# Rotary embedding in an attention stage: the sine product moves from VectorE to ScalarE and GpSimd

**Profiler page.** One profiled execution on the slowest core, in us unless ns is written; L12 is line 12 of the kernel. 1 busy time (PEld: TensorE's weight loads), 2 busy tenths in 40 slices (PEclk: granted clock), 3 DMA queues, 4 the chain that ended last, 5 costly groups with the idle time before them and its releaser, 6 DMA issues. The chain is left out here.

```text
span 1336.9 us, 20906 instructions
## 1 busy us (share of the span) xinstructions
PE 1209.8 (90%) x6200; PEld 855.2 (64%) x6201; DVE 581.8 (44%) x1282; ACT 553.5 (41%) x1002; POOL 405.9 (30%) x441
## 2 busy tenths in 40 slices
PE   4798999999999998969987868899999999899995
PEld 3475444444444437857875656688877888688884
DVE  3326777787787744444611325322232222322221
ACT  3463777677677662333211324222232222322221
POOL 7231243333333321110345621222322232232231
PEclk9755999999999998989998988999999999999997
DMA  4720111121121204322383466533344333533332
GB/s 149 19 64 24 42 48 43 39 51 47 33 56 40 64 1 166 111 87 48 47 135 41 28 153 220 138 54 62 58 100 93 63 56 54 141 57 53 63 58 29
DMA packets 66469, 94.77 MB, mean 71 GB/s; under 512 B 25367, under 2 KB 25623, under 8 KB 66277
## 3 DMA queue, kind: packets, MB, share of 16 engines
q1 hardware_dynamic: 47652, 56.59, 16.5%
q0 software_dynamic: 16448, 33.18, 15.8%
q10 hardware_dynamic: 2304, 4.20, 1.6%
HBM read 49.62 MB, written 27.37 MB: 58 GB/s over the span
## 5 line engine op out<-in xcount | busy, mean ns | idle before, releaser
L46 PE MATMUL e_ps_y<-W,e_hh 128*128 (+1 forms) x560 | 189.2, 420 | 21.6 <-DVE e_hl L1636 16.7
L46 PE MATMUL e_ps_g<-W,e_xh 128*128 (+1 forms) x560 | 185.6, 413 | 14.0 <-DVE W L901 10.7
L46 PE MATMUL e_ps_u<-W,e_xh 128*128 (+1 forms) x560 | 172.4, 389 | 0.0
L1445 POOL DMA_INDIRECT v<-xn,e_pairs x54 | 62.5, 1157 | 318.9 <-issue 240.9
L723 PEld LDWEIGHTS b_sc_t<-W 97*128 97x128 f32 x384 | 68.9, 191 | 137.6 <-ACT b_e L795 81.5
L723 PE MATMUL b_sc_t<-W 97*128 97x512 f32 (+3 forms) x384 | 146.1, 410 | 7.8 <-ACT b_e L795 4.4
L795 ACT ACTIVATE b_e<-b_sc_t 128x512 f32<-128x512 f32 (+3 forms) x256 | 119.6, 486 | 71.6 <-PE b_sc_t L723 69.0
L1636 DVE TENSOR_TENSOR e_hl<-e_ps_h,e_hh 128x512 fp32r<-128x512 f32 x70 | 48.4, 691 | 229.7 <-ACT e_hh L1599 229.7
L1631 DVE TENSOR_TENSOR v<-e_ps_u,v 128x512 f32<-128x512 f32 x70 | 48.3, 690 | 223.1 <-PE e_ps_u L46 223.0
L46 PEld LDWEIGHTS e_ps_y<-W,e_hh 128*128 128x128 f32 x560 | 105.8, 199 | 43.7 <-issue 24.1
L836 DVE CUSTOM_DVE_ANT_0 b_ring<-b_ring,mask_q 128x128 f32<-128x128 f32 (+3 forms) x256 | 119.0, 516 | 32.7 <-PE b_ring L703 31.6
(11 more groups left out here) (207 smaller groups left out, 1922.9 us busy)
## 6 DMA issues: line engine op xcount, KB each, us to landing
stage<-in_w SPq DMA_DIRECT2D x14, 1024.0 KB, 10.9
W<-W SPq DMA_DIRECT2D x128, 64.0 KB, 2.0
W<-b_lo SPq DMA_DIRECT2D x128, 64.0 KB, 2.0
stage<-in_wg SPq DMA_DIRECT2D x7, 1024.0 KB, 10.3
out<-c_h SPq DMA_DIRECT2D x16, 256.0 KB, 2.1
xn<-c_xn SPq DMA_DIRECT2D x16, 256.0 KB, 2.0
v<-xn ACTq DMA_DIRECT2D x16, 256.0 KB, 5.1
out<-v POOLq DMA_DIRECT2D x16, 256.0 KB, 8.1
```

What stands on the lines that cost most here:

```text
L46: last = pe.matmul(out, l, r, start=(i == 0), stop=(i == len(terms) - 1))
L1445: pool.indirect_dma_start(out=x[:, a.u, :], out_offset=None, in_=t["xn"], in_offset=bass.IndirectOffsetOnAxis(ap=pairs[:, a.r, 0:1], axis= ...
```

**Old kernel.**

- median of 3 runs: 1330.86 us (1329.15 to 1332.67)
- profiled execution: 1338.58 us, span 1336.9 us
- TensorE matmul busy: 1209.8 us (90%)
- VectorE busy: 581.8 us (44%)
- ScalarE busy: 553.5 us (41%)
- GpSimd busy: 405.9 us (30%)

**Computes.**

```python
# B, S, D = 2, 1024, 512; 16 heads of 32
qkv = (x @ W_qkv.T + b_qkv).reshape(B, S, N_HEADS, 3 * d_k)
q, k, v = jnp.split(qkv, 3, axis=-1)
def _rope(x):                        # D_ROPE = 32, all of a head
    rot = jnp.concatenate([-x[..., half:], x[..., :half]], axis=-1)
    return x * cos + rot * sin
q, k = _rope(q), _rope(k)
attn = jnp.einsum('bihk,bjhk->bijh', q, k) * scale
attn = softmax(where(causal, MASK_FILL, attn), axis=2)
out = jnp.einsum('bijh,bjhk->bihk', attn, v).reshape(B, S, D) @ W_out.T + b_out
```

**Change tried.** ScalarE copies the swapped product from its bank to `rn`, GpSimd multiplies `rn` by the sine in place and then adds it to `rc`; VectorE only makes the cosine product. The semaphore `rotated` becomes three: `cos_ok`, `other_ok` and `sin_ok`. TensorE's wait for the second bank of a projection is now for ScalarE's copy.

```diff
@@ -628,7 +630,12 @@
                 def step(kind, what, n, b, g):
                     if kind == "proj":
                         p, u = what, what % 2
-                        pool.wait_ge(rotated, 2 * place[kind, n, p])
+                        k, o = halves[p][1], place[kind, n, p]
+                        pool.wait_ge(other_ok, o)
+                        pool.tensor_tensor(rn[:, u, :], rn[:, u, :], cs[:, 1, k * QB:(k + 1) * QB], ALU.mult
+                                           ).then_inc(sin_ok, 1)
+                        pool.wait_ge(sin_ok, o)
+                        pool.wait_ge(cos_ok, o)
                         pool.tensor_tensor(rc[:, u, :], rc[:, u, :], rn[:, u, :], ALU.add).then_inc(roped, 1)
                     elif kind == "split":
                         p, u = what, what % 2
@@ -666,7 +673,7 @@
                         return
                     last, part = users[u - RING]
                     if last[0] == "proj":
-                        pe.wait_ge(rotated, 2 * (place[last] - 1) + part + 1)
+                        pe.wait_ge((cos_ok, other_ok)[part], place[last])
                     elif last[0] == "score":
                         pe.wait_ge(mx_ok, place[last])
                     else:
@@ -764,7 +771,14 @@
                 act.nop().then_inc(pv_out, 1)
 
                 def step(kind, what, n, b, g):
-                    if kind == "split":
+                    if kind == "proj":
+                        p, u = what, what % 2
+                        o = place[kind, n, p]
+                        if o > 2:
+                            act.wait_ge(roped, o - 2)
+                        act.wait_ge(turned, 2 * o)
+                        act.activation(rn[:, u, :], ring_bank((kind, n, p), 1)[:, :], ACT.Copy).then_inc(other_ok, 1)
+                    elif kind == "split":
                         p, u = what, what % 2
                         act.wait_ge(roped, place["proj", n, p])
                         sent = before(n, p)
@@ -816,10 +830,9 @@
                         if o > 2:
                             dve.wait_ge(lo_ok, o - 2)
                             dve.wait_ge(top_ok, (o - 2) * HPG)
-                        for i, dst in enumerate((rc, rn)):
-                            dve.wait_ge(turned, 2 * (o - 1) + i + 1)
-                            dve.tensor_tensor(dst[:, u, :], ring_bank((kind, n, p), i)[:, :],
-                                              cs[:, i, k * QB:(k + 1) * QB], ALU.mult).then_inc(rotated, 1)
+                        dve.wait_ge(turned, 2 * o - 1)
+                        dve.tensor_tensor(rc[:, u, :], ring_bank((kind, n, p), 0)[:, :],
+                                          cs[:, 0, k * QB:(k + 1) * QB], ALU.mult).then_inc(cos_ok, 1)
                     elif kind == "score":
                         qt, h, s = what
                         Q, K = qt // SPB, s // QB
```

More of the change, by code:

```diff
@@ L423, in phase_b @@
         turned = sem("turned")
-        rotated = sem("rotated")
+        cos_ok = sem("cos_ok")
+        other_ok = sem("other_ok")
+        sin_ok = sem("sin_ok")
         roped = sem("roped")
```

**Estimate beforehand.** The prediction took TensorE's order of work to set the attention stage's pace; 0.6 us a unit of exposed ScalarE copies over seven units, less about 2 us from VectorE, gave +2 us: 1333 us, between 1325 and 1345 in eight cases of ten.

**After the run.** Run time went up by 0.63%.

The changed kernel takes 1340.12 us (median of 4 runs, 1338.25 to 1340.75) where the kernel before took 1331.76 us in the same comparison: a ratio of 1.0063, 95% interval 1.0043 to 1.0082, so 5.7 to 10.9 us slower. The two profiled executions do not show this in their length, since the one of before (span 1336.9 us) was longer than its timed runs. The stretch that the change touches shows it. It reaches further than 476 us: the last exponential of the attention stage ends at 498.75 us in the kernel before.

A forecast was written before the change was run, and what follows sets the result against it.

The forecast's parts named there:

- VectorE's relief wins little: Attention stage: one 0.69 us product fewer for each of four projections, 2.8 us in 48, nearly all off the path.
- GpSimd's longer chain just fits: From swapped product to rotated tile: about 1.2 us longer, just fitting before the split at a unit's first projection.
- The rival of the prediction: Attention stage: ScalarE, held by copy and late split, exposes 1.7 us in seven units; about 1343 us; slower by over 0.3%: 0.33.
- the sum: Whole kernel: 0.6 us a unit for seven units, less about 2 us that VectorE gives back: +2 us, 1333 us.
- A quarter of the copies' 2.3 us is exposed, mostly at the later projections: ScalarE in the attention stage: four copies a unit take 2.3 us, of which 0.6 us a unit lengthens the time.
- A total of +2 us: Whole kernel: the change was forecast to add 2 us, giving 1333 us.
- The relief that did not come: Attention stage: VectorE, freed of its products, was to give back about 2 us.
- the copies' exposure: ScalarE's copies in the attention stage: 0.6 us a unit exposed, over seven units.
- within 0.3%: Whole kernel: the changed time stays within 0.3% of the kernel before, given a chance of 0.48.
- TensorE busy 46.84 of 48 us: Attention stage, 208 to 256 us: TensorE busy 46.84 of 48 us at full clock, so its order of work sets the pace.

**Why the prediction was half right.**

**The main cause.** The copy that ScalarE took over stands, with its wait for a PSUM bank that TensorE is still filling, ahead of a short copy and an exponential at the second projection of every unit. That delays the exponential by 0.29 us, TensorE's transposed scores wait 0.95 us instead of 0.69 for the exponentials behind it, and behind some of these waits the granted clock drops to half. With nothing changed but the order of two ScalarE instructions there (the bank's copy behind the short copy, from the second unit's projections on), the stretch from the attention stage's first exponential to its last took 382.5 us; it took 387.4 with the change as it was (386.9 in a second execution) and 382.0 before. Of the whole time's 8.4 us (5.7 to 10.9), and of the 5.1 us (3.1 to 7.0) in a second comparison on another chip, this stage's 5.4 us (4.9 in the second execution) are what the traces show.

**VectorE's relief wins little: right, and 2 us too generous.** The prediction read from the short waits of the query scores that VectorE was not what TensorE waited for, and still gave it back about 2 us. It gave nothing: those loads waited 12.1 us before and after, and with the two ScalarE instructions exchanged, and VectorE still relieved, six units took 293.64 us, as before. The Trainium skill ("Perfetto Trace Analysis", Optimizing Scalar/DVE Operations) says that offloading from VectorE to ScalarE or GpSimd may make sense where VectorE is saturated. This kernel lies on the other side of that condition: VectorE was busy 37.96 of 48 us, and offloading won nothing.

**GpSimd's longer chain just fits: right.** With VectorE making the copy and GpSimd multiplying and adding, the kernel took 1.0005 times the time of before (0.9992 to 1.0018). In the changed kernel the rotated tile of a unit's first projection is ready 0.2 us before ScalarE splits it; it was 1.5 us. The rival of the prediction, in which the copy and then a split whose tile comes late hold ScalarE up by 1.7 us a unit, came nearer in its total (1343 us; the sum gave 1333, and 1340.12 was measured), but not by that mechanism: ScalarE stood idle before no split for more than 0.2 us, and an undisturbed unit lost 0.28 us.

**A quarter of the copies' 2.3 us is exposed, mostly at the later projections: too high in size.** The prediction counted 0.6 us a unit, by a share that no row gave. An undisturbed unit lost 0.28 us, all of it at the second projection; the third and the fourth cost nothing, since with only the second one's copy moved six units took what they took before. The step to mend is that the copy was priced by its length alone. At the first projection ScalarE had idle time before and the copy fits in; at the second it has some too, 0.58 us, but a short copy already stood in front of that idle time, and the new copy, placed ahead of it, brought a wait of 0.37 us.

**What was missed: the clock.** The sum had no term for it, and it is the larger part: about 3.2 of the stage's 5.4 us, if most of the first unit's loss is put down to it. Two units of seven took 50.2 us where their neighbours took 49.2: about 1.0 us for each drop to half clock (1.2 GHz) of 3.4 us, 2.0 us together. The first unit, which begins at half clock, lost 1.77 us: 0.58 us up to its ninth exponential (at 130.7 us), while both kernels were at half clock, and the rest behind it, where the rise to 2.4 GHz came at 135.6 us instead of 132.1. So the 5.4 us are 1.8 in the first unit, 1.7 (six times 0.28) for the wait itself and 2.0 for the two drops. A total of +2 us was forecast. The relief that did not come and the clock both made it too low, the copies' exposure (4.2 us in the sum, 1.7 measured) made up for part of that by luck, and that the measured time lies between 1325 and 1345 us owes more to the width of that range than to the sum; "within 0.3%" was weighed as the likeliest, and that was not the case that came.

**TensorE busy 46.84 of 48 us: read too simply.** The prediction took it for an engine whose order of work sets the pace; it does, but within that order it is not full. In the kernel before TensorE was busy for 281.09 of the 288 us from 160 to 448 us, while its loads for the transposed scores waited 101.3 us, most of it for exponentials (the loads overlap the matmuls, which themselves waited 5.4 us); and 0.25 us more of one wait came out as 0.28 us of time. The Trainium skill ("Perfetto Trace Analysis", Identifying the Most-Contended Engine) says that matmul busy time is no good measure of how close a kernel is to its roofline, the best time it could have, because pipelined matmuls look shorter in a trace. This trace agrees as far as that a busy time of 281.09 in 288 us did not tell what a longer wait would cost.

**What stays open.** The part of the kernel behind the attention stage, which the change does not touch, scatters: from the last exponential to the end it took 832.5 us and 846.6 us in two executions of the changed kernel on two chips. So the differences of single spans say nothing; what the changed kernel lost beyond the stage's 5.4 us is not traced to anything, and of the 2.4 us (0 to 4.7) by which the kernel with the exchanged instructions is still above the kernel before, only 0.49 us are seen, in the stage's first unit. They go with the rise of the clock: counted from the stage's first exponential, the full clock came after 15.4 us before, 16.8 with the instructions exchanged and 18.9 in the changed kernel, and the first unit took 52.10, 52.59 and 53.87 us. What sets the moment of the rise is not shown. Against the kernel before, the intervals of the exchanged order (1.0018, 1.0000 to 1.0035) and of the change as it was (1.0038, 1.0023 to 1.0052) overlap; it is the stage's traces that set the two apart. That the drops of the clock follow the longer wait rests on where they fall and on their absence with the wait of 0.69 us: they were not induced in another way.

**What to carry to other kernels.**

Work moved to an engine with idle time costs its place in that engine's order, not only its length: a wait for a bank that isn't full yet holds up whatever stands behind it, so put such a copy behind work that is ready, and look at each place in the unit, as three of four here were free. Ask of the engine that is relieved whether anything waited for it; here nothing did. And price a longer wait of TensorE with the drop of the clock that may follow it: each drop here cost about as much as three to four of the waits (1.0 us against 0.28).

**What the runs showed of the hardware.**

A wait that was 0.25 us longer was followed by a drop to half clock in some cases. In the three executions whose transposed scores waited 0.95 us once in a unit (the changed kernel twice, and the one with VectorE multiplying by the sine) five drops of 3.4 us came in eighteen such waits, each 1.1 to 1.6 us after the wait's end. In the three executions with a wait of 0.69 us there (before, VectorE copying, the instructions exchanged), none came in eighteen. In the two executions of the changed kernel the second drop fell in different units. The Trainium skill ("TensorE: Matmul & The Clock Gate", What's actually happening) says that the window over which the chip judges activity runs freely and is not tied to the kernel's start; drops at 231.2 and 330.1 us in one execution and at 230.4 and 428.3 us in another agree with that.

GpSimd's second pass, with both operands in SBUF, left no trace in VectorE's instructions that read PSUM: the row maxima of 128x512 scores took 684 ns in the mean before and after, while GpSimd went from 17.83 to 22.55 us busy in the same 48 us.
